# Experts stage: output products ahead of the inner transposes, and expert numbers loaded eight at a time

## The chip, the cores and the metric

The program runs on one core of one Trainium2 chip. Its time is the device time of one execution, in microseconds (us). Three runs of the kernel before took 2244.47, 2243.88 and 2235.66 us, a median of 2243.88 us.

## The reference, cut to what matters

The reference runs four blocks one after another: a windowed attention over image pixels, a text embedding, a linear attention over the joined 384 tokens of each of 64 samples, and a mixture of experts. The change touches the last one alone.

```python
def _L0_ffn_ref(x, gate_w, gate_b, w1, w2, w3):
    logits = jnp.einsum('bsd,de->bse', x, gate_w) + gate_b
    probs = jax.nn.softmax(logits, axis=-1)
    top_probs, top_idx = jax.lax.top_k(probs, 2)
    top_probs = top_probs / jnp.sum(top_probs, axis=-1, keepdims=True)
    ...
    h1 = jnp.einsum('bsd,edh->bseh', x, w1)
    h2 = jnp.einsum('bsd,edh->bseh', x, w2)
    hidden = jax.nn.silu(h1) * h2
    expert_out = jnp.einsum('bseh,eho->bseo', hidden, w3)
    return jnp.einsum('bseo,bse->bso', expert_out, dispatch)
...
    h = h + _L0_ffn_ref(_layernorm(h, axis=-1), ...)
```

There are 24,576 tokens of 64 channels, 16 experts with a hidden width of 128, and each token goes through the two experts that its gate picks.

## The kernel before, in words

The program has four stages in a row: text, pixel windows, mixing (the linear attention and the gate), and experts. The mixing stage sorts the tokens: tokens with the same pair of experts are written together into pages of 128 rows in a DRAM tensor called `pages`, 320 of them. A row holds the token's 64 values, its normalised values in 16-bit halves, its row number in the output, a code for its pair of experts, and its two gate shares.

The experts stage (function `experts`, from line 1536) takes the pages two at a time, which makes 160 groups. One group is one step `g` of a software pipeline, written once in a helper `run` (line 1576): nine steps are written out (g = -1 to 7), then a hardware loop of 18 rounds with eight steps each, then ten steps written out. `u` is the step's place in its eight. Each engine runs its own body for step g, and the bodies are tied together by counting semaphores. Within an engine the order is the order of the text.

What one group goes through, and the names used below:

- SyncE loads its rows into `rows` (line 1591), eight slots deep.
- TensorE turns the rows, `p_x` (line 1637): two transposes. VectorE copies them to `xt` (line 1696).
- TensorE multiplies by the two first weight matrices of both experts of both pages, `p_h` (line 1630): eight matmuls into one of two double banks.
- ScalarE takes the silu of one half, `act1` (line 1674, called act in the profile).
- VectorE multiplies it by the other half and the gate share, `hid` (line 1709): four instructions.
- TensorE transposes that, `p_ht` (line 1643): four transposes. These are the inner transposes.
- ScalarE copies them to `hid_t` (line 1670).
- TensorE multiplies by the third weight matrix, `p_y` (line 1654): four products, which the profile shows as eight matmuls. These are the output products. There is one `p_y` bank for all groups.
- VectorE adds the token's old value, `y` (line 1702), which also empties the `p_y` bank.
- GpSimd scatters the rows to the output (line 1724), two indirect DMAs a group.

In step g the engines work on different groups. TensorE's order is: `p_h` of group g, `p_x` of group g+1, `p_ht` of group g-1, `p_y` of group g-2. ScalarE's is: `hid_t` of g-1, silu of g. VectorE's is: `xt` of g+1, `y` of g-2, `hid` of g. `p_y` of group g-2 waits on three things: that `hid_t` of g-2 is there, that the `p_y` bank was emptied (`y_done` at g-2 counts, that is `y` of group g-3), and, by its place, all that stands ahead of it on TensorE.

Which experts a group needs is known only at run time. VectorE works the numbers out of the page codes into `chosen` (`table`, line 1682), for the first 16 pages and then for the other 304 in one call at step -1 (line 1698), and TensorE's sequencer loads four of them, the numbers of one group, into registers (`experts_of`, line 1609). It does so after the inner transposes, and once more for the last two groups of the round before in steps u = 0 and u = 1 (line 1650), whose registers did not outlive the loop's turn.

Ahead of the first group TensorE runs 50 matmuls whose result nobody reads (`warm_up`, line 1605).

Of the kernel before, what the change touches and what calls it, by code (L numbers as in the profile page):

```python
# [22 lines left out]
FP32 = mybir.dt.float32  # L23
FP16 = mybir.dt.float16
# [4 lines left out]
ALU = mybir.AluOpType  # L29
# [3 lines left out]
C = 64  # L33
P = 128
# [132 lines left out]
W_AT, W_N = columns(W_PARTS)  # L167
# [1368 lines left out]
def experts(nc, n):  # L1536

    with ExitStack() as ctx:
        def sb(name, shape, dt=FP32):
            return ctx.enter_context(nc.sbuf_tensor(name, shape, dt))  # L1540
# [4 lines left out]
        J = PER_GROUP  # L1545
        GROUPS_E = PAGES // J
        SLOTS = 8
        FIRST = J * SLOTS
        SEEN = STEP_T + 2
        rows = sb("x_rows", [P, SLOTS, J, ROW], U32)  # L1550
        xt = sb("xt", [P, 2, J, P], FP16)
        page_codes = sb("page_codes", [1, PAGES, SEEN], U32)
        code_top = sb("code_top", [1, PAGES], I32)
        chosen = sb("chosen", [1, PAGES, 2], I32)
        act1 = sb("act1", [P, 2, 2 * J, P])
        hid = sb("hid", [P, 2, 2 * J, P])
# [9 lines left out]
        s = {name: n.sem("x_" + name) for name in names.split()}  # L1566
        rows_in = [n.sem(f"x_rows_in{k}") for k in range(SLOTS)]
        y_sent = [n.sem(f"x_y_sent{k}") for k in range(SLOTS)]
        out_rows = n.out.rearrange("b t c -> (b t) c")
        page_rows = n.pages.rearrange("(g j p) w -> g p j w", j=J, p=P)  # L1570
        page_heads = n.pages.rearrange("(o g p) w -> o g p w", o=1, p=P)[:, :, 0:SEEN, ROW_CODE]
        ident16 = n.h[:, F16_AT["ident16"][0]:F16_AT["ident16"][1]]
        ident = n.f[:, F32_AT["ident"][0]:F32_AT["ident"][1]]

        with nc.Block() as block:
# [25 lines left out]
            @block.tensor  # L1601
            def _(pe):
                mm = nc.tensor.matmul

                def warm_up(times):
                    for _ in range(times):
                        mm(p_y[:, 0:256], ident16, n.h[:, 0:256], start=True, stop=True)

                def experts_of(u, i):
                    at = bass.ds(FIRST * i + J * u, J) if not isinstance(i, int) else slice(FIRST * i + J * u, FIRST * i + J * u + J)  # L1610
                    return nc.values_load_multi_w_load_instructions(chosen[0:1, at, :].rearrange("o j e -> o (j e)"), engines=[mybir.EngineType.PE],
                                                                    min_val=0, max_val=E_N - 1, skip_runtime_bounds_check_because="chosen by a table of expert numbers")[1]

                loaded = {}
                warm_up(40)

                def body(g, u, i, nxt, cur, prev, old):
                    v = u % 2
                    un, i_n = (u + 1) % SLOTS, i + 1 if u == SLOTS - 1 else i
                    if nxt and not cur:  # L1620
                        warm_up(10)
                        pe.wait_ge(s["top_first"], 1)
                    if cur and u == 0:
                        loaded[0] = experts_of(0, i)
# [8 lines left out]
                    if nxt:  # L1633
                        pe.wait_ge(rows_in[un], 16 * (i_n + 1))
                        wait(pe, s["x_copied"], g + 1)
                        for j in range(J):
                            last = nc.tensor.transpose(p_xt[:, P * j:P * j + P], rows[:, un, j, ROW_X:ROW_X + C].bitcast(FP16), ident16)  # L1637
                        last.then_inc(s["x_turned"], 1)
                    if prev:
                        pe.wait_ge(s["hid_done"], g)  # L1640
                        wait(pe, s["t_copied"], g - 2)
                        for je in range(2 * J):
                            last = nc.tensor.transpose(p_ht[1 - v][:, P * je:P * je + P], hid[:, 1 - v, je, :], ident)  # L1643
                        last.then_inc(s["t_ready"], 1)
                    if nxt and cur and u < SLOTS - 1:
                        loaded[u + 1] = experts_of(u + 1, i)
                    if isinstance(g, int) and g == SLOTS - 1:
                        pe.wait_ge(s["top_rest"], 1)
                    if old:
                        before = loaded[u - 2] if u >= 2 else experts_of((u - 2) % SLOTS, i - 1)  # L1650
                        pe.wait_ge(s["t_copied"], g - 1)
                        wait(pe, s["y_done"], g - 2)
                        for je, e in enumerate(before):
                            last = mm(p_y[:, P * (je // 2):P * (je // 2) + P], hid_t[:, v, je, :],  # L1654
                                      n.w[:, bass.ds(e * C + W_AT["w3"][0], C)].unsqueeze(1).broadcast_to([P, 2, C]),
                                      start=(je % 2 == 0), stop=(je % 2 == 1))
                        last.then_inc(s["y_ready"], 1)

                run(pe, body)

# [17 lines left out]
            @block.vector  # L1678
            def _(dve):
                V = nc.vector  # L1680

                def table(part, loaded_sem, top_sem):
                    dve.wait_ge(loaded_sem, 16)
                    V.tensor_reduce(code_top[:, part], page_codes[:, part, :], X, ALU.max).then_inc(top_sem[0], 1)  # L1684
                    dve.wait_ge(top_sem[0], 1)
                    V.tensor_scalar(chosen[:, part, 0], code_top[:, part], E_N - 1, None, ALU.bitwise_and)
                    V.tensor_scalar(chosen[:, part, 1], code_top[:, part], 4, None, ALU.logical_shift_right).then_inc(top_sem[1], 1)

                table(slice(0, FIRST), s["codes_first"], (s["max_first"], s["top_first"]))

                def body(g, u, i, nxt, cur, prev, old):
                    v = u % 2
                    if nxt:
                        dve.wait_ge(s["x_turned"], g + 2)  # L1694
                        wait(dve, s["h_ready"], g)
                        V.tensor_copy(xt[:, 1 - v, :, :].rearrange("p j t -> p (j t)"), p_xt).then_inc(s["x_copied"], 1)  # L1696
                    if nxt and not cur:
                        table(slice(FIRST, PAGES), s["codes_rest"], (s["max_rest"], s["top_rest"]))
                    if old:
                        uo = (u - 2) % SLOTS  # L1700
                        dve.wait_ge(s["y_ready"], g - 1)
                        V.tensor_tensor(y[:, uo, :, :], p_y[:, 0:J * P].rearrange("p (j k c) -> p j k c", j=J, k=2)[:, :, 0, :],  # L1702
                                        rows[:, uo, :, 0:C].bitcast(FP32), ALU.add).then_inc(s["y_done"], 1)
                    if cur:
                        dve.wait_ge(s["silu_done"], g + 1)
                        wait(dve, s["t_ready"], g - 1)
                        for je in range(2 * J):
                            at = ROW_GATE + je % 2
                            last = V.scalar_tensor_tensor(hid[:, v, je, :], by_expert(p_h[v])[:, je, 1, :], rows[:, u, je // 2, at:at + 1].bitcast(FP32),  # L1709
                                                          act1[:, v, je, :], ALU.mult, ALU.mult)  # L1710
                        last.then_inc(s["hid_done"], 1)

                run(dve, body)

# [70 lines left out]
```

## Time and profile before

| | us |
|---|---|
| median of three runs | 2243.88 |
| the profiled execution, its own time | 2236.95 |
| its span, from the first to the last instruction | 2235.2 |
| text stage, about | 0 to 285 |
| pixel windows, about | 285 to 1100 |
| mixing, about | 1100 to 1661 |
| experts | 1661 to 2235 |

Busy time over the whole span: TensorE 1885.0 us (84%), its weight loads 1147.9 us (51%), VectorE 1644.2 us (74%), ScalarE 1267.0 us (57%), GpSimd 1192.3 us (53%). These shares run over stages with different limits, so they say little of the experts stage. PE is TensorE's matmul row, PEld its weight loads, DVE is VectorE, ACT is ScalarE, POOL is GpSimd, and PEldq is TensorE's sequencer. PEclk is the share of TensorE's full clock that was granted.

### The profile page before, as it was taken

The page shows a single profiled execution, that of the slowest core. Times are in us where ns is not written, and L with a number is a line of the kernel's source. Part 1 is how long each engine was busy: PE and PEld are TensorE (multiplying, and loading weights), DVE is VectorE, ACT ScalarE, POOL GpSimd, SP SyncE. Part 2 cuts the span into 40 slices and gives each one's busy share as a digit, 9 for nine tenths or more (in the row PEclk, how much of TensorE's full clock was granted, in tenths as well). Part 3 has the DMA queues.
Part 4 walks back from the last instruction along what each step waited for, and adds up shares of the span by engine and source line. Part 5 has one row for each costly group of instructions (what it writes and reads, how often), then busy time and mean ns, then how long its engine had stood idle before and what let it go on. Part 6 is the DMA issues. An engine that isn't in the chain of part 4 may idle for free. (4 is left out here: it accounts for less than half of the span.)

```text
span 2235.2 us, 42987 instructions
## 1 busy us (share of the span) xinstructions
PE 1885.0 (84%) x11012; PEld 1147.9 (51%) x11013; DVE 1644.2 (74%) x4901; ACT 1267.0 (57%) x2317; POOL 1192.3 (53%) x1420
## 2 busy tenths in 40 slices
PE   4888689999999999999678888888627888888886
PEld 2555533333333333333256676666526666666665
DVE  5999869999999999999637777777614444444443
ACT  3888757676777777767456666666402333333332
POOL 0000066767676767676204666666644555555555
PEclk9888789999999999999889999999759999999999
DMA  8655312222222222222000000000121222222211
GB/s 188 136 131 127 117 38 77 93 75 94 75 94 75 94 75 94 75 94 75 0 1 15 28 28 29 28 28 27 33 45 42 52 50 51 55 56 55 54 46 23
DMA packets 122220, 143.80 MB, mean 64 GB/s; under 512 B 16974, under 2 KB 103873, under 8 KB 113808
## 3 DMA queue, kind: packets, MB, share of 16 engines
q1 hardware_dynamic: 105744, 123.37, 20.2%
q0 software_dynamic: 16384, 19.37, 2.7%
q8 instruction: 37, 0.61, 0.1%
q14 instruction: 55, 0.45, 0.1%
HBM read 101.73 MB, written 45.09 MB: 66 GB/s over the span
## 5 line engine op out<-in xcount | busy, mean ns | idle before, releaser
L1724 POOL DMA_INDIRECT out_h<-y,x_rows x320 | 314.4, 983 | 262.2 <-DVE y L1702 199.5
L1670 ACT ACTIVATE hid_t<-p_ht 128x512 f32<-128x512 f32 x160 | 95.5, 597 | 380.2 <-PE p_ht L1643 380.2
L982 POOL TENSOR_TENSOR tree<-xs 128x1024 f32<-128x1024 f32 x64 | 164.7, 2573 | 253.1 <-POOLq L79 253.1
L815 PE MATMUL p_kv<-xs,wv 128*128 128x512 f32 x512 | 262.6, 595 | 0.0
L1702 DVE TENSOR_TENSOR y<-p_y,x_rows 128x128 f32<-128x128 f32 x160 | 46.7, 292 | 291.7 <-PE p_y L1654 291.7
L779 PE MATMUL p_kv<-xs,wk 128*128 128x512 f32 x512 | 233.0, 598 | 0.0
L1479 POOL DMA_INDIRECT pages<-rows,place_i x192 | 194.7, 1014 | 67.8 <-issue 67.2
L1654 PE MATMUL p_y<-w,hid_t 128*128 x1280 | 182.7, 284 | 30.9 <-issue 23.2
L854 ACT ACTIVATE w_wide<-p_w 128x512 f32<-128x512 f32 x256 | 152.2, 595 | 70.8 <-PE p_w L801 62.1
L1654 PEld LDWEIGHTS p_y<-w,hid_t 128*128 128x128 f32 x1280 | 155.0, 190 | 62.9 <-issue 62.8
L1630 PE MATMUL p_h<-w,xt 128*128 x1280 | 170.4, 275 | 15.8 <-DVE xt L1696 10.3
L1709 DVE SCALAR_TENSOR_TENSOR hid<-p_h,x_rows,act 128x128 f32<-128x128 f32 x640 | 178.9, 342 | 1.7 <-ACT act L1674 1.7
L922 DVE TENSOR_TENSOR qk<-p_kv,qs 128x512 f32<-128x512 f32 x256 | 165.3, 683 | 10.0 <-PE p_kv L779 2.4
L951 DVE TENSOR_TENSOR wv_prod<-p_kv,w_wide 128x512 f32<-128x512 f32 x256 | 169.4, 685 | 1.0 <-PE p_kv L815 1.0
L912 DVE TENSOR_REDUCE agg<-wv_prod 128x32 f32<-128x512 f32 x256 | 166.1, 670 | 2.3
L998 POOL TENSOR_TENSOR ex_rstd<-ex,rstd 128x512 f32<-128x512 f32 x64 | 81.3, 1270 | 154.8 <-ACT ex L868 154.8
L1643 PE MATMUL p_ht<-f,hid 128*128 128x128 f32 x640 | 105.4, 288 | 61.8 <-DVE hid L1709 61.7
L1630 PEld LDWEIGHTS p_h<-w,xt 128*128 128x128 f16 x1280 | 124.8, 97 | 37.3 <-issue 19.5
L779 PEld LDWEIGHTS p_kv<-xs,wk 128*128 128x128 f32 x512 | 93.1, 192 | 93.8 <-issue 63.5
L849 ACT ACTIVATE squares<-xs 128x2048 f32<-128x2048 f32 x64 | 127.1, 1987 | 0.0
L801 PE MATMUL p_w<-w_parts,h 128*128 128x512 f16 x256 | 98.8, 386 | 19.4 <-ACT w_wide L854 15.9
L1643 PEld LDWEIGHTS p_ht<-f,hid 128*128 128x128 f32 x640 | 67.5, 141 | 86.9 <-DVE hid L1709 86.4
(285 smaller groups left out, 4533.6 us busy)
## 6 DMA issues: line engine op xcount, KB each, us to landing
xs<-in_x SPq DMA_DIRECT2D x64, 1024.0 KB, 5.0
pages<-pad SPq DMA_DIRECT2D x16, 1320.0 KB, 9.3
x_rows<-pages SPq DMA_DIRECT2D x160, 132.0 KB, 2.2
out_h<-y,x_rows POOLq DMA_INDIRECT x320, 2.2
ids<-in_ids SPq DMA_DIRECT2D x16, 256.0 KB, 5.2
pos<-in_pos SPq DMA_DIRECT2D x16, 256.0 KB, 3.4
pages<-rows,place_i POOLq DMA_INDIRECT x192, 2.3
raw<-in_w SPq DMA_DIRECT2D x4, 512.0 KB, 11.9
```

The costliest lines, as they stand in the source:

```text
L779: mm(p_kv[c % 3][:, :], n.wk[:, :], window_order(xs[:, u, px[c]]), start=True, stop=True).then_inc(s["k_ready"], 1)
L815: mm(p_kv[(c + 1) % 3][:, :], n.wv[:, :], window_order(xs[:, uv, px[c]]), start=True, stop=True).then_inc(s["v_ready"], 1)
L912: V.tensor_reduce(chunk_windows(agg[:, :], c), wv[:, c % 2, :].rearrange("p (col row k) -> p col row k", col=16, row=2), X, ALU.add).then_ ...
L922: V.tensor_tensor(qk[:, c, :].rearrange("p (col row k) -> p col row k", col=16, row=2), p_kv[c % 3][:, :].rearrange("p (col row k) -> p co ...
L951: V.tensor_tensor(wv[:, c % 2, :], p_kv[(c + 1) % 3][:, :], w_wide[:, c % 2, :], ALU.mult).then_inc(s["wv_done"], 1)
L982: G.tensor_tensor(tree1[:, :].rearrange("p (y rowx) -> p y rowx", y=8), xs[:, un, :].rearrange("p (y h rowx) -> p y h rowx", h=2, rowx=128 ...
L1479: G.indirect_dma_start(out=n.pages, out_offset=bass.IndirectOffsetOnAxis(ap=place_i[:, (u - 8) % 4, r:r + 1], axis=0), in_=rows[:, (u - 8) ...
L1630: last = mm(p_h[v][:, 2 * P * je:2 * P * je + 2 * P], xt[:, v, je // 2, :], n.w12[:, bass.ds(e, 1), part, :, :].rearrange("p o w h -> p (o ...
L1643: last = nc.tensor.transpose(p_ht[1 - v][:, P * je:P * je + P], hid[:, 1 - v, je, :], ident)
L1654: last = mm(p_y[:, P * (je // 2):P * (je // 2) + P], hid_t[:, v, je, :], n.w[:, bass.ds(e * C + W_AT["w3"][0], C)].unsqueeze(1).broadcast_ ...
L1709: last = V.scalar_tensor_tensor(hid[:, v, je, :], by_expert(p_h[v])[:, je, 1, :], rows[:, u, je // 2, at:at + 1].bitcast(FP32), act1[:, v, ...
L1724: nc.gpsimd.indirect_dma_start(out=out_rows, out_offset=bass.IndirectOffsetOnAxis(ap=rows[:, uo, j, ROW_NO:ROW_NO + 1], axis=0), in_=y[:, ...
```

## The change

TensorE's body: the output products of g-2 now stand ahead of the inner transposes of g-1. VectorE's body: `hid` of g now stands ahead of `y` of g-2. ScalarE's body and every semaphore that a product, a transpose or a copy waits on are as before. `experts_of` takes the numbers of two groups at once, at odd steps after the inner transposes, at u = 0 ahead of `p_h`, and at u = 0 once more ahead of the output products for the last two groups of the round before. The table for the other 304 pages is made in four calls of 76 pages, at the end of VectorE's steps 3 to 6, in place of one at step -1. The first rows are turned ahead of the last warm-up matmuls, and there are 24 of these in place of 50.

```diff
+        REST_AT, REST_PARTS = 3, 4
+        REST = (PAGES - FIRST) // REST_PARTS
...
-                def experts_of(u, i):
-                    at = bass.ds(FIRST * i + J * u, J) if not isinstance(i, int) else ...
-                    return nc.values_load_multi_w_load_instructions(chosen[0:1, at, :]...)[1]
+                def experts_of(u, groups, i):
+                    at = bass.ds(FIRST * i + J * u, groups * J) if not isinstance(i, int) else ...
+                    held = nc.values_load_multi_w_load_instructions(chosen[0:1, at, :]...)[1]
+                    return {u + k: held[2 * J * k:2 * J * (k + 1)] for k in range(groups)}
...
-                warm_up(40)
+                warm_up(16)
...
                     if nxt and not cur:
-                        warm_up(10)
+                        pe.wait_ge(rows_in[un], 16 * (i_n + 1))
+                        for j in range(J):
+                            last = nc.tensor.transpose(p_xt[...], rows[:, un, j, ...], ident16)
+                        last.then_inc(s["x_turned"], 1)
+                        warm_up(8)
                         pe.wait_ge(s["top_first"], 1)
                     if cur and u == 0:
-                        loaded[0] = experts_of(0, i)
+                        loaded.update(experts_of(0, 2, i))
...
+                    if old:
+                        if u == 0:
+                            loaded.update(experts_of(SLOTS - 2, 2, i - 1))
+                        chosen_e = loaded[(u - 2) % SLOTS]
+                        pe.wait_ge(s["t_copied"], g - 1)
+                        wait(pe, s["y_done"], g - 2)
+                        for je, e in enumerate(chosen_e):
+                            last = mm(p_y[...], hid_t[:, v, je, :], n.w[...], ...)
+                        last.then_inc(s["y_ready"], 1)
                     if prev:
                         pe.wait_ge(s["hid_done"], g)
                         wait(pe, s["t_copied"], g - 2)
                         for je in range(2 * J):
                             last = nc.tensor.transpose(p_ht[1 - v][...], hid[:, 1 - v, je, :], ident)
                         last.then_inc(s["t_ready"], 1)
-                    if nxt and cur and u < SLOTS - 1:
-                        loaded[u + 1] = experts_of(u + 1, i)
+                    if nxt and cur and u % 2 == 1 and u < SLOTS - 1:
+                        loaded.update(experts_of(u + 1, 2, i))
                     if isinstance(g, int) and g == SLOTS - 1:
-                        pe.wait_ge(s["top_rest"], 1)
-                    if old:
-                        before = loaded[u - 2] if u >= 2 else experts_of((u - 2) % SLOTS, i - 1)
...
+                        pe.wait_ge(s["top_rest"], REST_PARTS)
```

And in VectorE's body, where `hid` of g stands between the two places of `y`:

```diff
-                    if nxt and not cur:
-                        table(slice(FIRST, PAGES), s["codes_rest"], (s["max_rest"], s["top_rest"]))
-                    if old:
-                        uo = (u - 2) % SLOTS
-                        dve.wait_ge(s["y_ready"], g - 1)
-                        V.tensor_tensor(y[:, uo, :, :], p_y[...], rows[:, uo, :, 0:C]..., ALU.add).then_inc(s["y_done"], 1)
                     if cur:
...
+                    if old:
+                        uo = (u - 2) % SLOTS
+                        dve.wait_ge(s["y_ready"], g - 1)
+                        V.tensor_tensor(y[:, uo, :, :], p_y[...], rows[:, uo, :, 0:C]..., ALU.add).then_inc(s["y_done"], 1)
+                    if isinstance(g, int) and REST_AT <= g < REST_AT + REST_PARTS:
+                        k = g - REST_AT
+                        table(slice(FIRST + REST * k, FIRST + REST * (k + 1)), s["codes_rest"], ..., k)
```

## Rows read from the trace of the kernel before

**Rows 1.** One round of the loop: busy us and instructions by engine, TensorE's clock.
```profile
core 0: us, PE busy (x) PEld busy (x) DVE busy (x) ACT busy (x) POOL busy (x), PEclk, DMA share, GB/s
1897.68:1925.03 27.35, 22.36 (x176) 18.19 (x177) 12.30 (x48) 8.65 (x18) 15.69 (x17) 1.00 0.21 55
```

**Rows 2.** The chain of waits, one step of the loop: start, length, what.
```profile
1904.83 1.17 PE p_y L1654 x8
1906.02 0.04 DVE y L1702
...
1906.49 0.87 DVE hid L1709 x3
1907.40 0.66 PE p_ht L1643 x4
...
1908.13 1.17 PE p_y L1654 x8
```

**Rows 3.** Timeline of step u = 1: start, length, engine, line, what, idle before it.
```profile
1899.09 1.11 DVE L1709 SCALAR_TENSOR_TENSOR hid<-p_h,x_rows,act 128x128 f32<-128x128 f32 x4
...
1900.12 0.28 DVE L1696 COPY xt<-p_x 128x256 f16<-128x256 f16 x1
...
1900.26 0.66 PE L1643 MATMUL p_ht<-f,hid 128*128 128x128 f32 x4 [0.43 <-DVE hid L1709]
1900.95 0.60 ACT L1670 ACTIVATE hid_t<-p_ht 128x512 f32<-128x512 f32 x1 [2.73 <-PE p_ht L1643]
...
1901.44 0.59 ACT L1674 ACTIVATE act<-p_h 128x512 f32<-128x512 f32 x1
...
1901.52 1.16 PE L1654 MATMUL p_y<-w,hid_t 128*128 x8 [0.61 <-issue]
...
1902.51 1.03 PE L1630 MATMUL p_h<-w,xt 128*128 x8
```

**Rows 4.** Timeline of the last steps.
```profile
2222.15 1.12 DVE L1709 SCALAR_TENSOR_TENSOR hid<-p_h,x_rows,act 128x128 f32<-128x128 f32 x4
...
2225.16 0.29 DVE L1702 TENSOR_TENSOR y<-p_y,x_rows 128x128 f32<-128x128 f32 x1 [1.89 <-PE p_y L1654]
...
2225.71 1.15 PE L1654 MATMUL p_y<-w,hid_t 128*128 x8 [0.59 <-DVE y L1702]
...
2230.82 0.98 POOL L1724 DMA_INDIRECT out_h<-y,x_rows  x1 [0.30 <-issue]
```

**Rows 5.** Loads of expert numbers, by line: duration ns least/median/most.
```profile
L1611 PEldq TENSOR_LOAD <-chosen x200: 326/332/558, 1666.9 to 2224.4; - x100
```

**Rows 6.** Timeline of the stage's start.
```profile
1669.38 1.22 PE L1630 MATMUL p_h<-w,xt 128*128 x8 [0.47 <-DVE xt L1696]
...
1676.98 2.67 DVE L1684 TENSOR_REDUCE code_top<-page_codes 1x304 int32<-1x2432 uint32 x1 [7.74 <-DMA page_codes<-pages]
...
1680.35 1.10 DVE L1709 SCALAR_TENSOR_TENSOR hid<-p_h,x_rows,act 128x128 f32<-128x128 f32 x4
...
1680.57 1.89 PE L1630 MATMUL p_h<-w,xt 128*128 x8 [9.84 <-DVE xt L1696]
...
1682.45 1.06 PE L1643 MATMUL p_ht<-f,hid 128*128 128x128 f32 x4
...
1684.05 0.59 ACT L1674 ACTIVATE act<-p_h 128x512 f32<-128x512 f32 x1
1684.67 1.13 DVE L1709 SCALAR_TENSOR_TENSOR hid<-p_h,x_rows,act 128x128 f32<-128x128 f32 x4 [1.68 <-ACT act L1674]
...
1687.76 1.12 DVE L1709 SCALAR_TENSOR_TENSOR hid<-p_h,x_rows,act 128x128 f32<-128x128 f32 x4
```

**Rows 7.** Busy us and granted clock of stretches with idle time on TensorE.
```profile
1160.00:1170.00 10.00, 7.13 (x35) 4.82 (x34) 6.50 (x30) 8.35 (x16) 0.99 (x1) 1.00 0.00 1
1088.00:1092.00 4.00, 2.68 (x6) 1.42 (x7) 1.36 (x3) 0.89 (x3) 1.15 (x1) 0.58 0.00 0
2220.00:2224.00 4.00, 2.22 (x17) 1.82 (x17) 1.63 (x7) 1.08 (x2) 1.89 (x2) 1.00 0.01 0
```

More of the change, by code:

```diff
@@ L1607, in warm_up @@
                         mm(p_y[:, 0:256], ident16, n.h[:, 0:256], start=True, stop=True)
-                def experts_of(u, i):
-                    at = bass.ds(FIRST * i + J * u, J) if not isinstance(i, int) else slice(FIRST * i + J * u, FIRST * i + J * u + J)
-                    return nc.values_load_multi_w_load_instructions(chosen[0:1, at, :].rearrange("o j e -> o (j e)"), engines=[mybir.EngineType.PE],
+                def experts_of(u, groups, i):
+                    at = bass.ds(FIRST * i + J * u, groups * J) if not isinstance(i, int) else slice(FIRST * i + J * u, FIRST * i + J * (u + groups))
+                    held = nc.values_load_multi_w_load_instructions(chosen[0:1, at, :].rearrange("o j e -> o (j e)"), engines=[mybir.EngineType.PE],
                                                                     min_val=0, max_val=E_N - 1, skip_runtime_bounds_check_because="chosen by a table of expert numbers")[1]
+                    return {u + k: held[2 * J * k:2 * J * (k + 1)] for k in range(groups)}
                 loaded = {}
-                warm_up(40)
+                warm_up(16)
                 def body(g, u, i, nxt, cur, prev, old):
@@ L1620, in body @@
                     if nxt and not cur:
-                        warm_up(10)
+                        pe.wait_ge(rows_in[un], 16 * (i_n + 1))
+                        for j in range(J):
+                            last = nc.tensor.transpose(p_xt[:, P * j:P * j + P], rows[:, un, j, ROW_X:ROW_X + C].bitcast(FP16), ident16)
+                        last.then_inc(s["x_turned"], 1)
+                        warm_up(8)
                         pe.wait_ge(s["top_first"], 1)
                     if cur and u == 0:
-                        loaded[0] = experts_of(0, i)
+                        loaded.update(experts_of(0, 2, i))
                     if cur:
@@ L1632, in body @@
                         last.then_inc(s["h_ready"], 1)
-                    if nxt:
+                    if nxt and cur:
                         pe.wait_ge(rows_in[un], 16 * (i_n + 1))
-                        wait(pe, s["x_copied"], g + 1)
+                        pe.wait_ge(s["x_copied"], g + 1)
                         for j in range(J):
@@ L1638, in body @@
                         last.then_inc(s["x_turned"], 1)
+                    if old:
[5 more added lines that the diff above has]
+                        for je, e in enumerate(chosen_e):
+                            last = mm(p_y[:, P * (je // 2):P * (je // 2) + P], hid_t[:, v, je, :],
+                                      n.w[:, bass.ds(e * C + W_AT["w3"][0], C)].unsqueeze(1).broadcast_to([P, 2, C]),
+                                      start=(je % 2 == 0), stop=(je % 2 == 1))
+                        last.then_inc(s["y_ready"], 1)
                     if prev:
@@ L1644, in body @@
                         last.then_inc(s["t_ready"], 1)
-                    if nxt and cur and u < SLOTS - 1:
-                        loaded[u + 1] = experts_of(u + 1, i)
+                    if nxt and cur and u % 2 == 1 and u < SLOTS - 1:
+                        loaded.update(experts_of(u + 1, 2, i))
                     if isinstance(g, int) and g == SLOTS - 1:
-                        pe.wait_ge(s["top_rest"], 1)
-                    if old:
-                        before = loaded[u - 2] if u >= 2 else experts_of((u - 2) % SLOTS, i - 1)
[L1651 to L1657, printed above, removed]
+                        pe.wait_ge(s["top_rest"], REST_PARTS)
                 run(pe, body)
@@ L1680, in _, with table @@
                 V = nc.vector
-                def table(part, loaded_sem, top_sem):
+                def table(part, loaded_sem, top_sem, before=0):
                     dve.wait_ge(loaded_sem, 16)
                     V.tensor_reduce(code_top[:, part], page_codes[:, part, :], X, ALU.max).then_inc(top_sem[0], 1)
-                    dve.wait_ge(top_sem[0], 1)
+                    dve.wait_ge(top_sem[0], before + 1)
                     V.tensor_scalar(chosen[:, part, 0], code_top[:, part], E_N - 1, None, ALU.bitwise_and)
@@ L1696, in body @@
                         V.tensor_copy(xt[:, 1 - v, :, :].rearrange("p j t -> p (j t)"), p_xt).then_inc(s["x_copied"], 1)
-                    if nxt and not cur:
-                        table(slice(FIRST, PAGES), s["codes_rest"], (s["max_rest"], s["top_rest"]))
-                    if old:
-                        uo = (u - 2) % SLOTS
-                        dve.wait_ge(s["y_ready"], g - 1)
-                        V.tensor_tensor(y[:, uo, :, :], p_y[:, 0:J * P].rearrange("p (j k c) -> p j k c", j=J, k=2)[:, :, 0, :],
-                                        rows[:, uo, :, 0:C].bitcast(FP32), ALU.add).then_inc(s["y_done"], 1)
                     if cur:
@@ L1711, in body @@
                         last.then_inc(s["hid_done"], 1)
+                    if old:
+                        uo = (u - 2) % SLOTS
+                        dve.wait_ge(s["y_ready"], g - 1)
+                        V.tensor_tensor(y[:, uo, :, :], p_y[:, 0:J * P].rearrange("p (j k c) -> p j k c", j=J, k=2)[:, :, 0, :],
+                                        rows[:, uo, :, 0:C].bitcast(FP32), ALU.add).then_inc(s["y_done"], 1)
+                    if isinstance(g, int) and REST_AT <= g < REST_AT + REST_PARTS:
+                        k = g - REST_AT
+                        table(slice(FIRST + REST * k, FIRST + REST * (k + 1)), s["codes_rest"], (s["max_rest"], s["top_rest"]), k)
                 run(dve, body)
```

## The prediction, made before the changed kernel was run

> **What bounds the kernel now.** The change lives in the experts stage, so the page's shares over the whole span are of no use; I read the stage. First the busy table of one round of its loop [rows 1]: eight steps take 27.35 us, and in them TensorE is busy 22.36 us, VectorE 12.30, ScalarE 8.65, GpSimd 15.69. No engine fills the round, so an order of waits bounds it. Then the chain of waits for one step [rows 2]: output products (start 1904.83) to `y` (1906.02) to `hid` (its last three from 1906.49) to inner transposes (1907.40) to the next output products (1908.13). It closes after 3.30 us. So today's period is a circle through TensorE and VectorE, and the reader should see in it that `y` stands ahead of `hid` on VectorE and that `p_ht` stands ahead of `p_y` on TensorE. Third, the timeline of a step [rows 3] for what runs beside the circle: after the inner transposes ScalarE copies `hid_t` (1900.95) and takes the silu (1901.44 to 1902.03) while TensorE does the output products. The silu is ready before `y` is done, so ScalarE's two instructions cost nothing now.
>
> **The circle after the change.** Two places swap. On VectorE, `y` of g-3 now comes behind `hid` of g-1. On TensorE, `p_y` of g-2 comes ahead of `p_ht` of g-1. `p_y` of g-2 still waits until the one `p_y` bank was emptied, which is `y` of g-3. Put together: `hid`(g-1), `y`(g-3), `p_y`(g-2), `p_ht`(g-1), `hid_t`(g-1), silu(g), `hid`(g). All seven are in series, since ScalarE keeps `hid_t`(g-1) ahead of silu(g). The output products, which ran beside ScalarE's work, are now in line with it. Added up from the end of one `hid` to the end of the next:
>
> - end of `hid` to end of `y`: +0.20. The instruction behind `hid` on VectorE today, `xt`, starts 0.08 before `hid` ends (1900.12 against 1899.09+1.11) [rows 3]; with the 0.29 us of `y` [rows 4] that leaves 0.20. Its products are long there, so it waits for nothing.
> - end of `y` to start of `p_y`: +0.26. Before, this wait shows only once, in the last step: `y` ends at 2225.45, the products start at 2225.71 [rows 4]. Nearest other row, a wait released by VectorE that needs no register arithmetic behind it: `hid` ends 1900.20, `p_ht` starts 1900.26, 0.06 [rows 3]. Bounds 0.06 and, with more register work inside the loop, 0.36. I take the row of the very wait, 0.26.
> - `p_y` start to what follows on TensorE: +1.00 (1901.52 to 1902.51) [rows 3]. Between 0.95 and 1.15 (its full length).
> - inner transposes 0.66, hop to ScalarE 0.03, `hid_t` to silu start 0.49, silu 0.59: +1.77 [rows 3].
> - silu to `hid`: 0.03 (1684.64 to 1684.67) [rows 6], and `hid` 1.12 [rows 4]: +1.15.
>
> Sum 4.38, say 4.39 with rounding of the hops, against 3.30 now.
>
> The output products count fully, since TensorE's own work no longer hides anything: `p_h` and `p_x` of the next group fall into the wait from the end of `p_ht` to the next `y`, 4.39+0.20-2.12 = 2.47 us (2.12 is 0.20+0.26+1.00+0.66). They need some 1.2 of it.
>
> The Trainium skill, Perfetto Trace Analysis, section Optimizing Tensor Performance, says that independent matmul groups should rotate through different PSUM banks so that one group's evacuation overlaps the next group's matmuls. Here one bank takes all output products. Read by that rule alone the change would add only the evacuation and its hop, 0.46 us a step; the rest of my increase is the products themselves, which lose ScalarE's cover.
>
> **The loads of expert numbers.** A load of four holds TensorE's sequencer for 0.33 us, 200 times [rows 5]. They become 100 loads of eight. Today the second load at u = 1 shows: 0.60 us between `p_ht` and `p_y` [rows 3] against 0.07 in an ordinary step (1907.40+0.66 to 1908.13) [rows 2]. After the change they fall into the 2.47 us of waiting. At odd steps one load has 1.2 us of room. At u = 0 two loads of eight and the loop's turn stand there: at 0.55 each (0.60-0.07, and I take a load of eight to cost what one of four does) they just fit, at twice that they stick out by some 1.2 us. I take 0.2 us in each of 19 rounds, 4 us, bounds 0 and 23. What shows of the loads today (0.5 us at u = 1, less at u = 0) is no gain of its own: the 3.404 us a step used below holds it, and 4.39 takes its place.
>
> **The start.** `hid` of group 0 waited for the table of 304 pages, whose codes landed at 1676.98 while `p_h` of group 0 had run from 1669.38; `hid` began at 1680.35 [rows 6]. After the change it waits only for `p_h` and the silu, 1669.38+1.22+0.62 or so, which is 1671.2. With 26 warm-up matmuls fewer, and the first rows to be waited for instead, I expect `p_h` within 1 us of its old place; but some of the clock is lost: right after the stall `p_h` took 1.89 and `p_ht` 1.06 at the lower clock [rows 6], and three cold steps give a part back. Gain 9 us, bounds 7 and 12. The four quarter tables (a quarter of 2.67 us, and two short ones) lie in VectorE's step behind `y`, where it waits over 2.5 us for the silu: nothing. If the codes landed later than step 3 they would stall it, but 1676.98 is earlier than that.
>
> **The tail.** From the end of the last `hid` (2223.27) to the end of the span (2235.2) it took 11.9 us [rows 4]. After: 0.20+0.26+1.00+0.66+0.64 to `hid_t`, then products and `y` 0.26+1.15+0.33, then two scatters and what lies behind them. Today GpSimd comes out of the loop with older scatters left over (its last starts 3.6 us after the last `y`); at 4.39 us a step it has none left. Gain 1 us, bounds -1 and 2.
>
> **The sum.** The last `hid` of group 2 ends at 1688.88 [rows 6], of group 159 at 2223.27 [rows 4]: 157 steps in 534.4 us, 3.404 each with the slow first steps of each round. After, 157 x 4.39 = 689.2, plus 4. Change: +158.8 - 9 - 1 = +149. The profiled execution took 2236.95 us (span 2235.2 and 1.75 around it), which gives 2386. The median of the runs is 7 us above that execution and the mean of the four 3 above; I add 3: **2389 us**, 6.5% slower.
>
> **The rivals.**
>
> *Half clock for part of the steps.* TensorE would stand still for about 1.2 us in each step and be busy about 64% of it (22.36/8 of 4.39). The clock was 1.00 over a stretch with 71% busy and over one with 56% (2.22 of 4.00, in the tail); it was 0.58 in one where TensorE had stood still for over 3 us just before [rows 7]. So I expect full clock. If it fell, `p_ht` would cost 0.4 more [rows 3, 6] and the products in proportion 0.7: in a quarter of the steps +43 us, 2432; in all, 2562. 8%.
>
> *The silu chain alone becomes the bound, and it is faster.* If `y` of g-3 does not really come behind `hid` of g-1 for the products, the circle is `p_ht`, `hid_t`, silu, `hid`: 0.66+0.03+0.49+0.59+0.03+1.12 and 0.05 to the next, 2.97 us. That is the order's promise, and the chain of today would support it: the silu ends 0.3 to 0.9 us before `hid` can start. It decides at the point where `p_y` starts before `hid` ends. 157 x 2.97 = 466, so 2237+3+4-68-10 = 2166. What speaks against it is the wait for `y_done`, which the change leaves, and VectorE's strict order, which puts `y` last. 4%.
>
> *TensorE's own work is the bound.* The table shows TensorE busiest, and then filling its idle time would bring a step down towards 2.80 us (22.36/8), 157 x 2.80 = 440, and 2237+3-94-10 = 2136 in all. The chain of waits, which passes to VectorE in each step, speaks against it. 1%. The Trainium skill, Perfetto Trace Analysis, section Identifying the Most-Contended Engine, takes the engine of highest occupancy for the bottleneck and tells one to optimise it first.
>
> *It cancels out.* Something in the new circle overlaps that I put in series, `p_y` beside `hid`'s last instructions, so that the period stays near 3.45 us: about 2240. 3%.
>
> **How the numbers follow.** The first case has 84%. Its own ends: the hop to `p_y` at 0.06 and products at 0.95 give -0.25 a step, -39 us; 0.36 and 1.05 give +24; the loads -4 and +19; the start and tail 3 or so each way. Not all at once: 2345 to 2425. To leave no more than 2 in 10 out I stretch the upper end towards a partly lowered clock: 2340 to 2435. A measurement of this kernel can tell 0.5%, 11 us, from no change. Faster by over that 5%, within it 3%, slower 92%.
>
> **What would show it.** The idle time ahead of `p_y` is put down to `y`, about 1.2 us in every step; `p_ht` waits for nothing; the chain of waits runs through ScalarE's two lines in each step, where now it touches neither; the silu is what `hid` waits for; eight steps take about 35 us. The table's stall at 1670 to 1680 is gone. I am wrong if `p_y` starts before `hid` ends, or if the clock leaves 1.00 inside the loop.

## The result and the profile after

The changed kernel took 2380.10 us, median of four runs (2376.64 to 2384.60), against 2240.63 us (2235.66 to 2244.47) for the kernel before: a ratio of 1.0625, 95% interval 1.0593 to 1.0657. The forecast was 2389. The profiled execution is the one of 2376.64 us, with a span of 2374.8, against 2235.2 before. The ratios are of executions in the chip's faster state; of all those used below one was in the slower (2244.61 us, of TensorE's order alone).

One round of the loop, eight steps from one `hid` to the one eight later (busy us and instructions by engine, as in [rows 1]):

```profile
core 0: us, PE busy (x) PEld busy (x) DVE busy (x) ACT busy (x) POOL busy (x), PEclk, DMA share, GB/s
1893.88:1928.58 34.70, 22.01 (x176) 18.21 (x176) 12.17 (x49) 8.68 (x16) 15.70 (x17) 1.00 0.15 40
```

Every engine does the same work as in [rows 1], and the round takes 34.70 us in place of 27.35. The whole loss is waiting. Where it is, from the timeline of one step (start, length, engine, line, what, idle time before it and what ended it):

```profile
1893.88 1.13 DVE L1711 SCALAR_TENSOR_TENSOR hid<-p_h,x_rows,act 128x128 f32<-128x128 f32 x4 [2.81 <-ACT act L1683]
1894.92 0.28 DVE L1717 TENSOR_TENSOR y<-p_y,x_rows 128x128 f32<-128x128 f32 x1
...
1895.46 1.15 PE L1653 MATMUL p_y<-w,hid_t 128*128 x8 [1.76 <-DVE y L1717]
...
1896.46 0.60 PE L1661 MATMUL p_ht<-f,hid 128*128 128x128 f32 x4
...
1897.09 0.60 ACT L1679 ACTIVATE hid_t<-p_ht 128x512 f32<-128x512 f32 x1 [3.25 <-PE p_ht L1661]
...
1897.58 0.59 ACT L1683 ACTIVATE act<-p_h 128x512 f32<-128x512 f32 x1
...
1898.21 1.13 DVE L1711 SCALAR_TENSOR_TENSOR hid<-p_h,x_rows,act 128x128 f32<-128x128 f32 x4 [2.81 <-ACT act L1683]
```

The seven pieces follow each other with no overlap but the start of one instruction before the end of the one ahead of it on the same engine, and 1898.21 - 1893.88 = 4.33 us. `y` ends at 1895.20 and the output products start at 1895.46; the inner transposes wait for nothing. In [rows 3] the output products started beside ScalarE's work. Summed over the run, the profile's page says the same (busy us, mean ns of one, then idle us before it, and what ended most of it):

```profile
L1711 DVE SCALAR_TENSOR_TENSOR hid<-p_h,x_rows,act 128x128 f32<-128x128 f32 x640 | 180.2, 344 | 447.2 <-ACT act L1683 447.2
L1653 PE MATMUL p_y<-w,hid_t 128*128 x1280 | 188.2, 289 | 238.6 <-DVE y L1717 237.8
```

VectorE waits 447.2 us for the silu where it waited 1.7 before, and TensorE 237.8 us for `y` where it waited 0.6, at the one place of [rows 4].

**Where the 139.6 us between the spans are.** From the end of `hid` of group 2 to that of group 159 it took 686.6 us (1676.16 to 2362.71) in place of 534.4: +152.2. Ahead of that the kernel was 12.7 us earlier (1676.16 against 1688.88), though its experts stage began 1.3 us later (first warm-up matmul at 1662.31 against 1661.03), so the start gained 14.0. The tail took 12.1 us in place of 11.9.

The start (same columns):

```profile
1667.35 1.04 PE L1637 MATMUL p_h<-w,xt 128*128 x8
...
1668.96 1.21 PE L1637 MATMUL p_h<-w,xt 128*128 x8 [0.47 <-DVE xt L1705]
1669.05 1.13 DVE L1711 SCALAR_TENSOR_TENSOR hid<-p_h,x_rows,act 128x128 f32<-128x128 f32 x4 [0.23 <-ACT act L1683]
...
1672.04 1.13 DVE L1711 SCALAR_TENSOR_TENSOR hid<-p_h,x_rows,act 128x128 f32<-128x128 f32 x4 [1.42 <-ACT act L1683]
...
1675.04 1.12 DVE L1711 SCALAR_TENSOR_TENSOR hid<-p_h,x_rows,act 128x128 f32<-128x128 f32 x4 [1.67 <-ACT act L1683]
...
1679.37 1.13 DVE L1711 SCALAR_TENSOR_TENSOR hid<-p_h,x_rows,act 128x128 f32<-128x128 f32 x4 [2.81 <-ACT act L1683]
```

There is a free experiment in the four lines of `hid`. The first step (2.99 us) has no output products yet. The second (3.00) has those of group 0 ahead of its inner transposes, in the new order, but there is no `y` that they would have to wait for. The third is the first whose products wait for a `y`, and it takes 4.33. Of the circle only `y` itself, 0.28 us on VectorE, is new in it besides.

### The profile page after: what moved, and what is told of

It is laid out like the page before. It is cut to its first block and busy times, and to the rows that moved or that the text cites. A ratio compares the mean times of both kernels' runs of the same rounds, so it can differ in the third digit from the quotient of the medians.

```text
span 2374.8 us, 42735 instructions
## 1 busy us (share of the span) xinstructions
PE 1887.2 (79%) x10986; PEld 1155.7 (49%) x10987; DVE 1642.5 (69%) x4910; ACT 1266.9 (53%) x2317; POOL 1191.7 (50%) x1420
## 5 line engine op out<-in xcount | busy, mean ns | idle before, releaser
L1711 DVE SCALAR_TENSOR_TENSOR hid<-p_h,x_rows,act 128x128 f32<-128x128 f32 x640 | 180.2, 344 | 447.2 <-ACT act L1683 447.2
L1653 PE MATMUL p_y<-w,hid_t 128*128 x1280 | 188.2, 289 | 238.6 <-DVE y L1717 237.8
L1637 PE MATMUL p_h<-w,xt 128*128 x1280 | 183.3, 282 | 11.2 <-issue 8.3
L854 ACT ACTIVATE w_wide<-p_w 128x512 f32<-128x512 f32 x256 | 152.2, 595 | 72.5 <-PE p_w L801 63.9
L1012 POOL TENSOR_TENSOR w_parts<-weight,w_hi 128x512 f16<-128x512 f32 x64 | 73.9, 1155 | 58.3 <-ACT w_hi L883 58.3
L1661 PE MATMUL p_ht<-f,hid 128*128 128x128 f32 x640 | 99.2, 279 | 0.0
L815 PEld LDWEIGHTS p_kv<-xs,wv 128*128 128x128 f32 x512 | 93.9, 193 | 8.2 <-issue 1.6
```

The source lines that it names most:

```text
L815: mm(p_kv[(c + 1) % 3][:, :], n.wv[:, :], window_order(xs[:, uv, px[c]]), start=True, stop=True).then_inc(s["v_ready"], 1)
```

## The experiments

All times are medians beside runs of the kernel before on the same chip; ratios are to it. "A step" is the distance between two `hid` of the trace, and "the 157 steps" are those from the end of `hid` of group 2 to that of group 159 in the profiled execution.

| kernel | TensorE | VectorE | us | ratio, 95% |
|---|---|---|---|---|
| changed kernel | new | new | 2380.10 | 1.0593 to 1.0657 |
| TensorE's order alone | new | old | 2213.21 | 0.9857 to 0.9891 |
| VectorE's order alone | old | new | 2173.46 | 0.9688 to 0.9722 |
| neither order | old | old | 2211.30 | 0.9855 to 0.9905 |

All four have the change's loads, table and warm-up. Neither swap alone costs anything, and one gains 38 us. Only the pair costs: 169 us over neither.

**VectorE's order undone** (TensorE's order alone)

```diff
+                    if old:  # y of g-2
                     if cur:  # hid of g
-                    if old:  # y of g-2
```

> The changed kernel with one thing undone: on VectorE `y` of g-2 stands ahead of `hid` of g again. TensorE keeps the output products ahead of the inner transposes, and the loads of eight stay. Circle theory (the loss is that `y`, and so the one bank of the output products, waits behind `hid`): with `y` ahead of `hid` the bank is empty long before `hid` ends, the products run beside ScalarE and VectorE again, and a step falls from 4.33 us to the ScalarE chain of 2.97 or, at odd steps, to TensorE's own work and one load, 3.2; mean about 3.1, 157 x (3.1 - 4.37) = -200, so about 2180 us, faster than the kernel before. Rival one (the place of the products on TensorE is what costs, by itself): no step gets shorter than about 4.3, about 2380. Rival two (loads of eight hold TensorE's sequencer): odd steps stay above 4 us and even ones fall, 2280.

Measured 2213.21 us, not about 2180. The direction is the circle theory's and both rivals fall, but the size was missed. The short steps take 2.99, every other one, with a load in it, 3.3, and the step that turns the round 4.66. In five rounds the turn takes 5.6 to 6.0; there the granted clock was about 0.7 in the mean of the step. The timeline of a step with a load:

```profile
1889.32 0.66 PE L1661 MATMUL p_ht<-f,hid 128*128 128x128 f32 x4 [0.39 <-DVE hid L1716]
...
1890.39 1.19 PE L1637 MATMUL p_h<-w,xt 128*128 x8 [0.41 <-issue]
...
1891.69 1.15 PE L1653 MATMUL p_y<-w,hid_t 128*128 x8
...
1892.69 0.60 PE L1661 MATMUL p_ht<-f,hid 128*128 128x128 f32 x4
```

Between two `p_ht` TensorE has no wait for another engine, only the load (0.41), and its row is full. In this order all of `p_h`, `p_x` and `p_y` must be issued between two inner transposes behind the load; at the turn there are two loads. The load is a sequencer instruction (its line in the changed kernel, duration ns least/median/most):

```profile
L1613 PEldq TENSOR_LOAD <-chosen x100: 587/592/782, 1665.4 to 2359.2; - x100
```

Eight numbers take 592 ns where four took 332 [rows 5], that is 65 ns a number and 72 a load. Loading twice as many at once halves the count, but one load of eight takes nearly as long as two of four (664).

**Two banks for the output products**

```diff
-        p_ht = [bank(f"p_ht{k}") for k in range(2)]
-        p_x, p_y = bank("p_x"), bank("p_y")
+        p_ht = [bank("p_ht0")] * 2
+        p_x, p_ys = bank("p_x"), [bank(f"p_y{k}") for k in range(2)]
...
-                        wait(pe, s["y_done"], g - 2)
+                        wait(pe, s["y_done"], g - 3)
```

> The changed kernel with both new orders kept, but the output products go to two banks in turn, so that they wait for `y` of the group before the last one; the second bank is taken from the inner transposes, which keep one (their copy is done before `hid` of the next group in any order). Circle theory: the wait of the products on the `y` behind `hid` goes, so a step falls to about 3.0 to 3.2 us, 2170 to 2200 in all, though no order was touched. If the orders themselves cost, by instruction issue or by TensorE's own sequence, it stays at 4.3 a step and 2380.

Measured 2223.44 us (0.9894 to 0.9933), above the 2170 to 2200 expected, and 157 us below the changed kernel with both orders untouched. So it is the wait for the bank that costs, not the orders. The miss is in the length of the steps: 3.00 and, with a load, 3.3, as above, and 4.72 at the turn, 3.35 in the mean of the 157 steps. In four rounds the turn took 5.6 to 6.3, with the clock near 0.7. The profiled execution took 2248.62 us, 25 more than the median, and these 25 lie ahead of the experts stage: its first `hid` came at 1699.97, some 30 us later than in the changed kernel, and its clock stood at 0.94 in the pixel stage already, where the kernel before had 0.99. The Trainium skill, Perfetto Trace Analysis, section Optimizing Tensor Performance, asks for this rotation of PSUM banks; this run agrees, with 157 us, twice what I had worked out from that rule alone (0.46 us a step, 72 us).

**VectorE's order alone**

```diff
-                    if old:   # output products of g-2
                     if prev:  # inner transposes of g-1, then the load
+                    if old:   # output products of g-2
```

> The changed kernel with TensorE's order undone: inner transposes of g-1, then load, then output products of g-2; VectorE keeps `hid` ahead of `y`. Circle theory: the products still wait for the `y` behind `hid`, but they now stand behind the transposes, which have 0.66 us of their own, so the bank is empty in time and the products run beside ScalarE. Bound is then the ScalarE chain 2.97 or TensorE's own work with its load: 3.0 to 3.3 a step, 2170 to 2210 in all. Rival (a late `y` costs by itself, wherever the products stand): 4.0 or more a step, above 2320.

Measured 2173.46 us: as expected, and the fastest of the four. A late `y` costs nothing where the products stand behind the transposes:

```profile
1884.28 1.12 DVE L1711 SCALAR_TENSOR_TENSOR hid<-p_h,x_rows,act 128x128 f32<-128x128 f32 x4 [1.34 <-ACT act L1683]
...
1885.33 0.28 DVE L1717 TENSOR_TENSOR y<-p_y,x_rows 128x128 f32<-128x128 f32 x1
...
1885.46 0.66 PE L1650 MATMUL p_ht<-f,hid 128*128 128x128 f32 x4 [0.44 <-DVE hid L1711]
...
1885.96 1.06 PE L1663 MATMUL p_y<-w,hid_t 128*128 x8
```

`y` ends at 1885.61, before the transposes leave room for the products at 1885.96. But for the turn (3.72, and up to 4.36 in the first two rounds) the steps take 2.99 to 3.02, the circle of four: `p_ht`, `hid_t`, silu, `hid`.

**Neither order**

> The changed kernel with both orders undone: what is left of the change are the loads of eight, the table in four parts and the shorter warm-up. The start is worth 14 us by the two traces. The loads: in the kernel before, the one ordinary step without a load (u = 7) took 2.98 us against 3.31 for those with one, so a load that looks hidden costs 0.33; half of them gone gives three more steps of 2.98 a round, and one load less shows at u = 1 (3.81 to 3.35). 1.45 us a round, 27 in all: about 2200 us. Rival (a load of eight takes twice as long as two of four did, or the sequencer hides it): start alone, 2226.

The edit is that of "VectorE's order undone" and that of "VectorE's order alone" together. Measured 2211.30 us, above the 2200 expected. Steps without a load fell to 2.98 as said, but those with one rose from 3.31 to 3.57 and more. In both kernels a step with a load is longer by the whole load: 0.33 for four numbers, 0.59 for eight. The gain is the start (14) and 11 to 13 us for the loads (11 by the 157 steps, 13 by the medians), not 27.

**The two orders without the rest of the change.** The kernel before, with `p_y` of g-2 ahead of `p_ht` of g-1 and `hid` ahead of `y`; loads of four, one table, 50 warm-up matmuls.

> The kernel before with the two new orders and nothing else of the change: loads of four in their old number, one table for 304 pages at step -1, 50 warm-up matmuls. Circle theory: the orders alone make the loss. A step takes 4.33 us as in the changed kernel; the loads fall into TensorE's wait and cost nothing, or up to 0.4 us in two steps of a round. The stall at the start stays, 14 us more than the changed kernel: 2390 to 2400 us. Rival (the loads of eight make a part of the loss): steps shorter than 4.33, below 2370.

Measured 2391.79 us (1.0656 to 1.0708). Steps take 4.33 here too. The 157 steps took 686.9 us, and 686.6 in the changed kernel, so the loads have no part in the loss. What is left between the two lies ahead of these steps, in the main the start: 11.7 us by their medians and 15 by the traces.

**VectorE's order in the kernel before.** Only `hid` ahead of `y`.

> The kernel before with `hid` ahead of `y` on VectorE and nothing else. The changed kernel with TensorE's order undone took 2173 us at 2.99 us a step. If that came from VectorE's order, this has 2.99 us in steps too, save those in which a load of four keeps TensorE late; TensorE's own work is 2.6 us and a load in every step adds 0.3 to 0.5, so 2.99 to 3.1 a step, a stall of 14 us at the start kept: about 2190 to 2205. If the loads of eight were what made it fast, the steps stay near 3.3: 2235.

Measured 2190.32 us (0.9761 to 0.9813): steps of 2.99 in most places, with loads of four. So the gain of the fast kernel is mostly VectorE's order; the 157 steps took 482.8 us here and 483.9 with the loads of eight. The loads have no part in the 17 us between 2190 and 2173 that these traces show; the start explains 12 to 14.

**The silu ahead of the copy, in the fast kernel**

```diff
-                    if prev:  # hid_t of g-1
                     if cur:   # silu of g
+                    if prev:  # hid_t of g-1
```

> The fastest kernel so far (the changed kernel with TensorE's old order) with one more swap: on ScalarE the silu of g stands ahead of the copy of `hid_t` of g-1. The 2.99 us circle of inner transposes, `hid_t`, silu, `hid` is then open, because the silu needs only `p_h`. Circle theory: a step falls to TensorE's own work, 2.6 us and half a load of 0.4 to 0.5 in the mean, 2.8 to 2.9 us: 157 x 0.13 = 20 us less than 2173, about 2150. Rival (a step is already bound by TensorE and its instruction issue): 2173, no change.

Measured 2116.05 us (0.9435 to 0.9479), better than the 2150 expected. The timeline of a step without a load:

```profile
1881.60 1.13 DVE L1711 SCALAR_TENSOR_TENSOR hid<-p_h,x_rows,act 128x128 f32<-128x128 f32 x4 [0.23 <-ACT act L1679]
...
1882.22 1.03 PE L1637 MATMUL p_h<-w,xt 128*128 x8
...
1883.09 0.28 PE L1644 MATMUL p_x<-h,x_rows 128*128 128x128 f16 x2
...
1883.20 0.61 PE L1650 MATMUL p_ht<-f,hid 128*128 128x128 f32 x4
...
1883.64 1.06 PE L1663 MATMUL p_y<-w,hid_t 128*128 x8
...
1883.92 1.13 DVE L1711 SCALAR_TENSOR_TENSOR hid<-p_h,x_rows,act 128x128 f32<-128x128 f32 x4 [0.23 <-ACT act L1679]
```

TensorE goes from one group of matmuls to the next with no idle time: 2.32 us is its own step. I had taken 2.6, and 2.80 in the prediction, from its busy time in rounds in which each group of matmuls ran by itself to its end; in a full row the groups overlap. The Trainium skill, Perfetto Trace Analysis, section Identifying the Most-Contended Engine, says that matmul busy time is no good measure of how close one is to the roofline, because pipelined instructions look smaller in the trace. That it misleads agrees with 2.80 against 2.32; but here it misled upwards. Steps with a load take 2.74, the turn 3.31 and the two behind it 2.93 to 2.99.

**The silu ahead of the copy, in the changed kernel.** The same swap on ScalarE, both orders of the change kept.

> The changed kernel, both its orders kept, with one more swap: on ScalarE the silu of g stands ahead of the copy of `hid_t` of g-1. Circle theory: the seven in series stay a circle only because the silu of g waits behind `hid_t` of g-1. With the silu ahead, `hid` of g no longer needs the inner transposes of g-1, so what is left is a circle over two steps: `p_h` 1.04, silu 0.63, `hid` 1.15, `y` and the hop 0.46, products 1.00, inner transposes 0.45 to 0.60, together 4.8, 2.4 a step. TensorE's own step (2.32, with its loads 2.7 in the mean) is then the bound: about 2125 to 2150 us. Rival (the products' wait for the late `y` costs a step by itself, whatever ScalarE does): 4.0 or more a step, above 2320.

Measured 2130.85 us (0.9498 to 0.9529), inside the 2125 to 2150 expected. Steps are 2.55 to 2.8, with two of 3.3 at the turn. One edit on ScalarE, an engine busy a quarter of a round, takes 249 us off the changed kernel. The products still wait for the late `y`; what is gone is that the next silu waits for them.

**Sixteen numbers at a time, in the fastest kernel**

```diff
-                        loaded.update(experts_of(0, 2, i))
+                        loaded.update(experts_of(0, 4, i))
...
-                    if nxt and cur and u % 2 == 1 and u < SLOTS - 1:
-                        loaded.update(experts_of(u + 1, 2, i))
+                    if nxt and cur and u == 3:
+                        loaded.update(experts_of(4, 4, i))
```

> The fastest kernel (VectorE's new order, silu ahead) with the expert numbers loaded sixteen at a time: at u = 0 for groups 0 to 3, at u = 3 for 4 to 7, and the eight of the last two groups as before. Loads of four took 332 ns and of eight 592, so 65 ns a number and 72 ns a load; a round's loads go from five of 592 (2.96) to two of 1112 and one of 592 (2.82). By number: 0.14 us a round, nothing to be measured, 2114. By load (the sequencer loses most where it stops): two stops fewer a round, 0.4 us each, 15 us less, 2101. If one long stop drains TensorE's queue where two short ones did not: some us more.

Measured 2112.36 us, ratio 0.9409 to 0.9443 against 0.9435 to 0.9479: the intervals overlap a little, so it can't be told from no change by them. The 157 steps took 420.4 us in place of 425.5. The 2101 of the count "by load" is not reached. The trace has more steps of 2.32, and one of 3.1 and one of 3.7 in each round in their place.

**TensorE's idle time filled, in the changed kernel**

```diff
                     if old:
+                        for _ in range(4):
+                            mm(p_fill[:, 0:256], ident16, n.h[:, 0:256], start=True, stop=True)
```

> The changed kernel with four more matmuls of 256 columns a step whose result nobody reads, put into TensorE's idle time ahead of its wait for `y`, into a bank of their own (taken from the inner transposes, which keep one). Some steps of the changed kernel ran at half clock after waits of 1.4 to 1.8 us, about 5 us in all. If TensorE's idle time brought the clock down, all steps take 4.33 now and the clock stays at 1.00 in the loop: 5 us less, 2375. If the clock falls for another reason the same number of long steps is left: 2380. In neither case does the circle change.

Measured 2369.99 us (1.0554 to 1.0606). In the profile no step of the loop is longer than 4.40 and the clock is 1.00; the changed kernel has eight steps of 4.45 to 5.67 there, in six of its 18 rounds, and two of them from 1735.83 on look like this (timeline of TensorE; then a table of the long stretch and of one at the lower clock):

```profile
1737.41 1.15 PE L1653 MATMUL p_y<-w,hid_t 128*128 x8 [1.92 <-DVE y L1717]
...
1739.07 1.89 PE L1637 MATMUL p_h<-w,xt 128*128 x8
...
1741.86 2.07 PE L1653 MATMUL p_y<-w,hid_t 128*128 x8 [0.69 <-DVE y L1717]
```

```profile
1700.00:2160.00 460.00, 295.67 (x2315) 244.50 (x2313) 159.69 (x630) 114.83 (x212) 207.14 (x211) 0.98 0.16 42
1742.00:1745.00 3.00, 3.00 (x14) 2.82 (x15) 0.00 (x0) 0.17 (x1) 1.97 (x2) 0.50 0.20 56
```

and the same first stretch with the filling:

```profile
1700.00:2160.00 460.00, 337.17 (x2757) 273.89 (x2756) 160.94 (x636) 115.07 (x212) 208.30 (x212) 1.00 0.16 42
```

So the circle is as long as before, and the idle time also brought the clock down in places. The kernel with matmuls that do nothing is the faster one, by 5 us in the 157 steps (681.6 against 686.6); the medians differ by 10, and the other five are not explained.

## Why the prediction was right, and where its steps missed

- **The circle.** Right, and this is shown from four sides: without the late `y` (2213), without the wait for the one bank (2223), with the products behind the transposes (2173), and with the silu let out of the circle (2131). Each opens it at another place, and each puts the kernel below the 2240 of the kernel before; the two orders alone, with nothing else, make the whole loss (2392).
- **Its length.** Forecast 4.39, measured 4.33. Term by term from the step shown: end of `hid` to end of `y` 0.19 (0.20); to the products 0.26 (0.26, from the single place in [rows 4] where this wait showed before); products to the end of the transposes 1.60 (1.66, the transposes take 0.60 behind matmuls and 0.66 behind a wait); ScalarE 1.11 with its hop (1.11); to `hid` and its end 1.17 (1.15). 157 times the 0.06 is 9 us. That 2389 was too high by just these 9 is luck: the start gained 5 us more than forecast and the loads cost 3 less, while the steps at the lower clock (5), the tail (1) and a later begin of the stage (1.3) went the other way.
- **The start.** Term mis-sized: 9 us forecast with bounds 7 and 12, 14.0 measured. The larger part, 3.3 us, is the step "I expect `p_h` within 1 us of its old place". With half the warm-up and the first rows turned inside it, `p_h` came 5.0 us after the first warm-up matmul (1667.35 against 1662.31), and 8.35 before (1669.38 against 1661.03). Another 1.6 us is the lower clock and the cold steps taken from [rows 6]. That clock followed the ten idle microseconds of the table's stall, and where the stall goes, it goes too: the second `p_h` took 1.21 and not 1.89, the first `p_ht` 0.66 and not 1.06, and the first steps took 3.0.
- **The loads.** 4 us forecast. The turn costs 0.06 in a round (4.39 in place of 4.33), 1 us in all. And the reasoning behind the term was wrong at two places, which cost nothing here because the loads fall into waiting. A load of eight does not cost what one of four does (592 against 332 ns). And "0.07 in an ordinary step" was not what a load costs in the kernel before: the only step of its round with no load behind its transposes (u = 7) took 2.98 us, all ordinary ones 3.31, so a load cost 0.33 that I had read as hidden. A row of before that I should have looked at (timeline, two `hid` in a row):

```profile
1919.45 1.12 DVE L1709 SCALAR_TENSOR_TENSOR hid<-p_h,x_rows,act 128x128 f32<-128x128 f32 x4
...
1922.43 1.13 DVE L1709 SCALAR_TENSOR_TENSOR hid<-p_h,x_rows,act 128x128 f32<-128x128 f32 x4
```

- **The tail.** 1 us of gain forecast, 0.3 of loss measured. The scatters nearly caught up, as said (the last starts 2.2 us after the last `y`, 3.6 before), but products and transposes ran at the lower clock (timeline of TensorE, changed kernel):

```profile
2363.16 2.07 PE L1653 MATMUL p_y<-w,hid_t 128*128 x8 [2.73 <-DVE y L1717]
2365.03 1.06 PE L1661 MATMUL p_ht<-f,hid 128*128 128x128 f32 x4
```

- **Half clock, 8%.** Its full case, a quarter of the steps, did not come, but it was no case of yes or no: eight long steps of 157, 5 us. The rows that I had leaned on [rows 7] showed the lower clock only behind a stand of over 3 us; here it came behind waits of 1.92. I had also put TensorE's idle time ahead of the products at 1.2 us a step; it was 1.4 to 1.9 (0.8 at the turn). My sign of being wrong, "if the clock leaves 1.00 inside the loop", was met.
- **The faster rival, 4%.** Rightly small for this change. Its number, 2166 from a circle of 2.97, is what VectorE's swap alone reaches (2.99, 2173): that edit was good by itself, and beside the other it made the loss.
- **The other two rivals, 1% and 3%.** Neither came: TensorE was busy 22.01 us of a round of 34.70, and with four more matmuls in each step the step stayed at 4.33; and no step of the loop came near 3.45.
- **The range.** For the products the working allowed up to 1.15 us, and the upper end of the range used 1.05. With 1.15 it would lie 16 us higher; the result is not near it.

## What to carry to other kernels

When two in-order engines each have a swap, lay the order of waits out for both together: each swap here was harmless or a gain by itself (-38 us, +2 us) and the pair cost 169 us, because the wait for the one output bank moved behind one engine's long work and ahead of the other's. Ask which instruction of another engine is queued behind the late one only by its place: the silu behind the copy needed nothing from it, and moving it was worth 57 us in the fast kernel and 249 in the slow one. The best versions found, VectorE's new order with the silu ahead, took 2116 and 2112 us, 5.4 to 5.7% below the kernel before.

## What the runs showed of the hardware that I had not expected

- TensorE's clock fell to its lower level (0.50, that is 1.2 of 2.4 GHz) within the loop although no wait there was longer than 1.92 us. A wait of 1.92 us stands once in each round, ahead of the products behind the turn, and in six of 18 rounds the clock fell 0.2 to 1.4 us after it had ended; in the other rounds it stayed. Filling each step's idle time with four matmuls kept it at 1.00. What tells the six rounds from the others stays open. With TensorE's order alone it fell in five rounds, behind two waits of 0.78 us at the turn.
- After VectorE's end the output products started 0.26 us later (140 of 158 places), the inner transposes in the kernel before 0.05 to 0.06, and `p_h` at the start, where it waited for `xt`, 0.14. The weights of the products and of `p_h` are addressed by registers, those of the transposes are not, and the trace has register instructions of 46 to 60 ns on TensorE's sequencer for the first two. That these make the difference is not shown. At u = 0, where a load stands ahead of the wait, the products took 0.16 (1908.19 to 1908.35); why is open.
- Loads of TensorE's registers took 332 ns for four numbers and 592 for eight. In a full row of matmuls (the fast kernel with the silu ahead) a step with a load of eight was 0.42 us longer, 2.74 against 2.32.
